# Output projection in other PSUM banks, and one weight remainder later on GpSimd, in a gated cross-attention layer

## The chip, the cores and the metric

The kernel runs on one core of a Trainium2 chip. Its engines are TensorE (PE), VectorE (DVE), ScalarE (ACT), GpSimd (POOL) and SyncE (SP, which issues the DMAs). The metric is the device time of one execution in microseconds.

## The reference

```python
x = x + tanh(g_xattn[0]) * attention(layernorm(x), ctx)      # x: 8 x 56 x 512, ctx: 8 x 1500 x 512
x = x + tanh(g_ffn[0]) * ffn(layernorm(x))

def attention(query, value):          # 32 query heads, 8 key/value heads of 128
    q, k, v = query @ wq / sqrt(128), value @ wk, value @ wv
    probs = softmax(q k^T)            # 4 query heads share one k and v
    return (probs @ v) @ wo           # wo: 4096 x 512

def ffn(x):                           # hidden size 1376, each weight tiled 4 times, rank-2 LoRA at half scale
    return linear2(silu(linear1(x)) * linear3(x))
```

All in float32.

## The kernel before

A float32 number is split in two parts of type fp32r, a high one (a copy that rounds, on ACT) and a low one, the remainder (a subtraction, on GpSimd or VectorE). A product is then three matmuls into the same PSUM bank, high by high, high by low, low by high, issued by `three` (lines 1062 to 1064). The tiles are named `..._hi` and `..._lo`; `qo` holds queries and later attention outputs.

The attention is 64 steps: 2 groups of key/value heads, 8 batches, 4 heads of a group (called p). A step s works on 4 query heads by 56 tokens (R = 224 columns) against 1500 context tokens in 12 chunks of 125. On TensorE, in `body`, the round of step s computes the keys of step s + 1 (`k_use`), on even p the values of two heads (`values`, 12 chunks through the ring of four banks 2 to 5), the scores of step s + 1 (`scores`, two chunks to a bank, banks 0 to 5) and then weighs the values with the probabilities of step s (`weigh`, bank 7, 24 matmuls, line 1152 with 448 columns and 1154 with 224). VectorE takes the maximum of the scores (L821 to L846), subtracts it in three thirds of four chunks each (L853, `sub_done`), ACT takes the exponential (L613) and its high part (L618), GpSimd the low part (L469, `p_lo_done`). ACT's `take_w` copies the weighed result out of its bank (L607, `w_taken`), GpSimd's `add_w` adds its two halves (L475), and VectorE's `out_use` multiplies by the inverse sums into `qo` (L909, `w_done`).

The last batch of the second group (LAST) ends differently. Steps 62 (p = 2) and 63 (p = 3) are its last. After the weighing of step 62 the output projection's first block is done by `project_all(0)`, ahead of the weighing of step 63, whose probabilities are not there yet. The projection has 8 blocks of 4 heads, `project_all(0)` to `(6)` and a last one written out. Each is 4 tiles of 112 tokens (t), each tile 4 heads by three matmuls of 512 columns, so 48 matmuls; the four tiles stay in PSUM banks 0 to 3 and add up over the blocks. These banks hold step 63's scores until they are subtracted, hence the wait on `sub_done`:

```python
                for t in range(NT):
                    if k == 0 and t % BANKC == 0:
                        pe.wait_ge(sub_done, STEPS * KUSES - 2 + t // BANKC)
```

A block needs its weights in two parts (`hi_part` on ACT, L546; `lo_part` on GpSimd, L431; both read the staged float32 copy, 128 x 2048) and its attention outputs in two parts (`split_out`: ACT's L622, and then GpSimd's L500 for block 0, VectorE's L917 for the others, 128 x 1792). Blocks 0 and 1 have their high parts between value chunks of step 62's round, after chunk 8 and after chunk 11 (L649), and their remainders on GpSimd one behind the other (L502). ACT then waits for `out_use` of step 61, does `split_out(1)`, then `take_w(62)`, then the exponentials of step 63 (L664 to L670). SP loads the next block's weights when a remainder has emptied a half of the staging (L398), and between them reloads saved outputs (L405). Every engine works through its instructions in the written order; a wait holds all behind it.

Behind the projection the second layer norm reads the four tiles (L1002), TensorE transposes the rows into the banks `LN_BANKS`, and the feed-forward part computes its 12 hidden chunks in pairs of banks `H_BANKS`.

Of the kernel before, what the change touches and what calls it, by code (L numbers as in the profile page):

```python
# [31 lines left out]
TT = 112  # L32
# [9 lines left out]
KUSES = 3  # L42
# [9 lines left out]
BANKC = 2  # L52
# [5 lines left out]
W4 = NF * HEADS4 * D  # L58
# [9 lines left out]
END = LN_USES + Q_USES  # L68
STEPS = G * B * PAIRS
K_BANKS = (6, 7, 6)  # L70
W_BANK, LAST_BANK = 7, 6
V_BANKS = (2, 3, 4, 5)


LN_BANKS = (6, 4, 5, 0, 7)
LN2_ORDER = (NF, *range(NF))
H_BANKS = ((1, 2), (3, 0), (4, 5))
T13_BANK, T2_BANK = 7, 6


# [45 lines left out]
def flamingo_kernel(nc, x, ctx, gx, gf, wq, wk, wv, wo, w1, w3, w2, a13, a2, b13, b2, out, q_dram, o_dram):  # L126
    es = ExitStack()
    with es:
# [293 lines left out]
        def _(pool):  # L422
# [49 lines left out]
            def add_w(s):  # L472

                pool.wait_ge(w_taken, s + 2)
                nc.gpsimd.tensor_tensor(w_sb[:, 0:R], w_sb[:, 0:R], w_sb[:, R:2 * R], ALU.add).then_inc(w_summed, 1)  # L475

            def body(it, g, b, then):
                for p in range(PAIRS):
                    s = it * PAIRS + p
                    if p < 3:  # L480
                        split_q(s + 1, b, p + 1)
                    elif then == NEXT_BATCH:
                        split_q(s + 1, b + 1, 0)
                    elif then == NEXT_GROUP:
                        split_q(s + 1, 0, 0)
                    if p == 3 and then == LAST:
                        add_w(s - 1)
                    probs_lo(s)
                    if p == 2 and then == NEXT_BATCH:
                        for q in range(PARTS):  # L490
                            ctx_lo(b * PARTS + (L_LOOP[g] + q), PART_SLOT[q], q)
                    elif p == 2 and then == NEXT_GROUP:
                        lo_part(L_SWITCH, SLOT[L_SWITCH], W4, wk_hi[:, :], wk_lo[:, :])
                        for q in range(PARTS):
                            ctx_lo(L_SWITCH + 1 + q, SLOT[L_SWITCH + 1 + q], q)
                    elif p == 3 and then == NEXT_GROUP:
                        lo_part(L_SWITCH + 1 + PARTS, SLOT[L_SWITCH + 1 + PARTS], W4, wv_hi[:, :], wv_lo[:, :])
                    if p == 2 and then == LAST:
                        pool.wait_ge(ot_hi_ready, 1)
                        nc.gpsimd.tensor_tensor(ot_lo[0], qo[:, head_cols(0)], ot_hi[0].bitcast(F32),  # L500
                                                ALU.subtract).then_inc(ot0_ready, 1)
                        for k in range(2):  # L502
                            lo_part(L_WO + k, SLOT[L_WO + k], W4, wo_hi[k], wo_lo[k])
                    else:
                        add_w(s)

# [29 lines left out]
        def _(act):  # L536
# [87 lines left out]
            def body(it, g, b, then):  # L624
                for p in range(PAIRS):
                    s = it * PAIRS + p
                    if p < 3:
                        split_q(b, p + 1, g == 1)
                    elif then == NEXT_BATCH:
                        split_q(b + 1, 0, g == 1)  # L630
                    else:
                        split_q(0, 0, True)
                    for j in range(KUSES):
                        k_hi_use(s + 1, j)
                        exp_use(s, j)
                        probs_hi(s, j)
                    if p == 3 and then == NEXT_GROUP:
                        hi_part(L_SWITCH + 1 + PARTS, W4, wv_hi[:, :])
                    if p % 2 == 1:
                        take_w(s)  # L640
                        continue
                    if p == 2 and then == NEXT_GROUP:
                        hi_part(L_SWITCH, W4, wk_hi[:, :])
                    for c in range(NCH):
                        v_hi_use(it * 2 + p // 2, c)
                        if p == 2 and then == LAST:
                            if c == 3:
                                split_out(0)
                            elif c in (8, 11):  # L649
                                hi_part(L_WO + c // 11, W4, wo_hi[c // 11])  # L650
                        if p == 0 or c % CPP != CPP - 1 or then == LAST:
                            continue
                        q = c // CPP
                        if then == NEXT_BATCH:
                            hi_part(L_LOOP[g] + q, NF * PW, part(cx_hi, q), later=b)
                        else:
                            hi_part(L_SWITCH + 1 + q, NF * PW, part(cx_hi, q))
                    if p == 2 and then == LAST:
                        break
                    take_w(s)  # L660
                if then != LAST:
                    return
                s = it * PAIRS + 3
                act.wait_ge(w_done, s)  # L664
                split_out(1)
                take_w(s - 1)
                for j in range(KUSES):
                    exp_use(s, j)
                    probs_hi(s, j)
                take_w(s, LAST_BANK)  # L670
# [82 lines left out]
        def _(dve):  # L753
# [245 lines left out]
            for t in range(NT):  # L999
                dve.wait_ge(x_loaded[t], 2 * 16)  # L1000
                dve.wait_ge(y_full, t + 1)
                nc.vector.scalar_tensor_tensor(x_t[:, t, :], banks[0:TT, t, :], tgate[0:TT, 0:1], x_t[:, t, :],  # L1002
                                               ALU.mult, ALU.add).then_inc(x1_ready, 1)
                dve.wait_ge(x1_ready, t + 1)
                variance(1, t)
                if t >= 1:
                    row_sums(t - 1)
                normalise_rows(1, t)
# [50 lines left out]
        def _(pe):  # L1059
# [98 lines left out]
            def project(k, j, t):  # L1158

                c = slice(j * TOK + t * TT, j * TOK + (t + 1) * TT)  # L1160
                wh, wl = w4(wo_hi[k % 2]), w4(wo_lo[k % 2])
                return three(banks[0:TT, t, :], ot_hi[k % 2][:, c], ot_lo[k % 2][:, c], wh[:, j, :], wl[:, j, :],
                             k == 0 and j == 0, k == NG4 - 1 and j == HEADS4 - 1)

            def project_all(k):

                pe.wait_ge(split_done, L_WO + k + 1)
                if k > 0:
                    pe.wait_ge(ot_ready, k)
                else:  # L1170
                    pe.wait_ge(ot0_ready, 1)
                for t in range(NT):
                    if k == 0 and t % BANKC == 0:
                        pe.wait_ge(sub_done, STEPS * KUSES - 2 + t // BANKC)
                    for j in range(HEADS4):
                        ins = project(k, j, t)
                ins.then_inc(blk_used, 1)
# [180 lines left out]
```

## Time and profile before

| | us |
|---|---|
| median of 3 runs | 1833.8 (1833.78 to 1834.19) |
| profiled execution, its own time | 1833.63 |
| its span, from the first to the last instruction | 1831.6 |
| TensorE busy in the span | 1789.5 |
| VectorE, ACT, GpSimd busy | 1333.4, 857.9, 833.1 |
| mean granted clock of TensorE | 0.992 of full |

The span is what the trace covers; the 2.0 us of the execution's own time beyond it lie around it. Busy times of matmuls overlap a little, as a matmul's row lasts until its results are out, while the next one has begun; starts are the safer numbers. All times of rows are in microseconds from the span's start.

### The profile page before, as it was taken

Reading aid. Unit: us, or ns where it says so; the run is one execution under the profiler, and the core shown is the slowest. Engines: PE = TensorE matmul, PEld = TensorE weight load, DVE = VectorE, ACT = ScalarE, POOL = GpSimd, SP = SyncE. Lnnn points to the kernel's source line nnn. Section 1 sums busy time; section 2 is a strip of 40 time slices with the busy share of each in tenths; the row PEclk is TensorE's granted clock in tenths of the full one; section 3 lists DMA queues with packets and bytes.
Section 4 is the critical chain, followed back from the end, with each engine's and each line's share of the span. In section 5 each row is a group of like instructions: output and inputs, shape, how many; then the busy total and the mean of one; then the engine's idle time right before and its main releaser. Section 6 shows DMA issues by size and latency. Waiting matters only on the chain.

```text
span 1831.6 us, 31570 instructions
## 1 busy us (share of the span) xinstructions
PE 1789.5 (98%) x11740; PEld 1639.8 (90%) x11740; DVE 1333.4 (73%) x2404; ACT 857.9 (47%) x1314; POOL 833.1 (45%) x462
## 2 busy tenths in 40 slices
PE   7999999999999999999999999999999999998987
PEld 6889999999999999998999999999999999996765
DVE  2257777877777877777877787777787777777566
ACT  3445545354545454545545453545453545444332
POOL 3424435263636263635635253636253635345452
PEclk9999999999999999999999999999999999998998
DMA  4610102010102020102322020202010100102410
GB/s 155 242 46 18 51 0 67 0 67 0 67 0 67 0 67 0 28 29 88 113 86 68 0 67 0 67 0 67 0 67 0 39 28 22 46 1 86 158 62 20
DMA packets 21816, 91.26 MB, mean 50 GB/s; under 512 B 2947, under 2 KB 2947, under 8 KB 19213
## 3 DMA queue, kind: packets, MB, share of 16 engines
q1 hardware_dynamic: 21773, 90.67, 14.4%
q8 instruction: 29, 0.48, 0.1%
q14 instruction: 14, 0.11, 0.0%
HBM read 82.40 MB, written 8.26 MB: 49 GB/s over the span
## 4 chain that ended last, share of the span: by engine, by line
PE 91%; DVE 5%; ACT 2%; DMA 1%; POOL 1%; issue 1%; SPq 0%; DVEq 0%; ACTq 0%
PE banks L1062 26%; PE banks L1063 26%; PE banks L1064 26%; PE banks L1152 9%; PE banks L1154 4%; DMA stage<-ctx 1%; POOL wk_lo L431 1%; DVE mx L821 0%; DVE wv_lo L917 0%; DMA stage<-wq 0%; DVE qs_lo L1020 0%; DVE qo L1043 0%; DVE qo L909 0%; DVE p_sb L1038 0%; ACT qs_hi L722 0%
## 5 line engine op out<-in xcount | busy, mean ns | idle before, releaser
L469 POOL TENSOR_TENSOR pt<-p_sb,pt 125x896 fp32r<-125x896 f32 x192 | 418.9, 2182 | 331.9 <-ACT pt L618 331.9
L1062 PE MATMUL banks<-wv_hi,cx_hi 128*125 128x256 f32 x1536 | 430.7, 280 | 1.6 <-DVE v_lo L813 1.6
L1063 PE MATMUL banks<-wv_lo,cx_hi 128*125 128x256 f32 x1536 | 430.7, 280 | 0.0
L1064 PE MATMUL banks<-wv_hi,cx_lo 128*125 128x256 f32 x1536 | 430.1, 280 | 0.0
L1062 PE MATMUL banks<-cx_hi,wk_hi 128*128 128x500 f32 (+1 forms) x832 | 327.3, 393 | 9.3 <-DVE p_sb L853 8.2
L1063 PE MATMUL banks<-cx_lo,wk_hi 128*128 128x500 f32 (+1 forms) x832 | 325.4, 391 | 0.0
L1064 PE MATMUL banks<-cx_hi,wk_lo 128*128 128x500 f32 (+1 forms) x832 | 325.0, 391 | 0.0
L431 POOL TENSOR_TENSOR cx_lo<-stage,cx_hi 128x1000 fp32r<-128x1000 f32 (+2 forms) x105 | 266.4, 2557 | 59.4 <-ACT cx_hi L546 49.9
L1062 PEld LDWEIGHTS banks<-wv_hi,cx_hi 128*125 128x125 f32 x1536 | 285.1, 186 | 3.4 <-DVE v_lo L813 2.2
L1063 PEld LDWEIGHTS banks<-wv_lo,cx_hi 128*125 128x125 f32 x1536 | 284.7, 185 | 1.3
L1064 PEld LDWEIGHTS banks<-wv_hi,cx_lo 128*125 128x125 f32 x1536 | 284.7, 185 | 0.0
L475 POOL TENSOR_TENSOR w_sb<-w_sb 128x224 f32<-128x224 f32 x64 | 42.6, 666 | 490.3 <-ACT w_sb L607 490.3
L807 DVE TENSOR_TENSOR k_lo<-banks,k_hi 128x500 fp32r<-128x500 f32 x192 | 129.1, 672 | 165.6 <-ACT k_hi L587 163.6
L1152 PE MATMUL banks<-pt,v_hi 125*128 125x448 f32 x768 | 244.4, 375 | 0.0
L593 ACT ACTIVATE v_hi<-banks 125x256 fp32r<-125x256 f32 x384 | 141.5, 383 | 219.3 <-PE banks L1064 212.1
L813 DVE TENSOR_TENSOR v_lo<-banks,v_hi 125x256 fp32r<-125x256 f32 x384 | 153.2, 420 | 122.8 <-ACT v_hi L593 120.4
L821 DVE TENSOR_REDUCE mx<-banks 125x224 f32<-125x1792 f32 (+1 forms) x128 | 196.6, 1536 | 44.5 <-PE banks L1064 44.5
L613 ACT ACTIVATE p_sb<-p_sb 125x896 f32<-125x896 f32 x192 | 182.0, 948 | 69.7 <-DVE p_sb L853 69.7
L607 ACT ACTIVATE w_sb<-banks 128x448 f32<-128x448 f32 x64 | 34.8, 544 | 382.9 <-PE banks L1154 382.9
L1062 PE MATMUL banks<-qs_hi,k_hi 128*125 128x224 f32 x768 | 209.3, 273 | 0.0
L1063 PE MATMUL banks<-qs_lo,k_hi 128*125 128x224 f32 x768 | 208.8, 272 | 0.0
L1064 PE MATMUL banks<-qs_hi,k_lo 128*125 128x224 f32 x768 | 208.6, 272 | 0.0
(149 smaller groups left out, 3405.3 us busy)
## 6 DMA issues: line engine op xcount, KB each, us to landing
stage<-ctx SPq DMA_DIRECT2D x96, 500.0 KB, 4.4
stage<-wq SPq DMA_DIRECT2D x8, 1024.0 KB
stage<-wo SPq DMA_DIRECT2D x8, 1024.0 KB
q_dram<-qo SPq DMA_DIRECT2D x4, 896.0 KB, 7.3
o_dram<-qo SPq DMA_DIRECT2D x4, 896.0 KB, 4.7
qo<-q_dram SPq DMA_DIRECT2D x4, 896.0 KB, 4.7
qo<-o_dram SPq DMA_DIRECT2D x4, 896.0 KB, 5.3
stage<-wk SPq DMA_DIRECT2D x2, 1024.0 KB
```

Of the source, the lines that this page charges most:

```text
L431: nc.gpsimd.tensor_tensor(lo, staging(slot, rows, width), hi.bitcast(F32), ALU.subtract).then_inc(split_done, 1)
L469: nc.gpsimd.tensor_tensor(third_of(pt_lo, j), third(j), third_of(pt_hi, j).bitcast(F32), ALU.subtract).then_inc(p_lo_done, 1)
L593: nc.scalar.activation(vh[0:CH, c, :], banks[0:CH, V_BANKS[c % len(V_BANKS)], 0:VW], copy).then_inc(v_hi_done, 1)
L613: nc.scalar.activation(own, own, ACT.Exp).then_inc(exp_done, 1)
L807: nc.vector.tensor_tensor(k_lo[:, c], banks[:, K_BANKS[q], 0:KW], k_hi[:, c].bitcast(F32), ALU.subtract).then_inc(k_done, 1)
L813: nc.vector.tensor_tensor(vl[0:CH, c, :], banks[0:CH, V_BANKS[c % len(V_BANKS)], 0:VW], vh[0:CH, c, :].bitcast(F32), ALU.subtract).then_in ...
L821: nc.vector.tensor_reduce(mx[0:CH, own], score[:, j0:j1, :, :].rearrange("p j c r -> p r j c"), AX.XY, ALU.max).then_inc(max_step, 1)
L1062: nc.tensor.matmul(dst, ah, bh, start=first, stop=False)
L1063: nc.tensor.matmul(dst, ah, bl, start=False, stop=False)
L1064: return nc.tensor.matmul(dst, al, bh, start=False, stop=last)
L1152: nc.tensor.matmul(banks[:, bank, 0:2 * R], vh[0:CH, c, i], pt_both[0:CH, c, :], start=c == 0, stop=False)
L1154: ins = nc.tensor.matmul(banks[:, bank, 0:R], vl[0:CH, c, i], pt_hi[0:CH, c, :], start=False, stop=c == NCH - 1)
```

## The change

- The four token tiles of the output projection go to banks 6, 7, 0, 2 (`Y_BANKS`) instead of 0, 1, 2, 3. Tile 0 waits for no subtraction, tile 1 for `take_w(62)`, which empties bank 7, tile 2 for the first third of step 63's subtraction (banks 0 and 1), tile 3 for the second third. Step 63 is weighed in bank 1 instead of 6.
- The second layer norm's transposes (`LN_BANKS`) and the hidden chunks (`H_BANKS`) get other banks to fit.
- GpSimd's remainder of weight block 1 moves behind `add_w(62)`, ahead of the low parts of step 63's probabilities.
- ACT's high part of weight block 0 moves from behind value chunk 8 to behind chunk 6, and `take_w(62)` from behind `split_out(1)` to ahead of it.

```diff
-W_BANK, LAST_BANK = 7, 6
+W_BANK, LAST_BANK = 7, 1
...
-LN_BANKS = (6, 4, 5, 0, 7)
+LN_BANKS = (1, 4, 5, 6, 3)
+Y_BANKS = (6, 7, 0, 2)
...
-H_BANKS = ((1, 2), (3, 0), (4, 5))
+H_BANKS = ((0, 2), (1, 3), (4, 5))
...
                     if p == 3 and then == LAST:
                         add_w(s - 1)
+                        lo_part(L_WO + 1, SLOT[L_WO + 1], W4, wo_hi[1], wo_lo[1])
                     probs_lo(s)
...
-                        for k in range(2):
-                            lo_part(L_WO + k, SLOT[L_WO + k], W4, wo_hi[k], wo_lo[k])
+                        lo_part(L_WO, SLOT[L_WO], W4, wo_hi[0], wo_lo[0])
...
-                            elif c in (8, 11):
+                            elif c in (6, 11):
                                 hi_part(L_WO + c // 11, W4, wo_hi[c // 11])
...
                 s = it * PAIRS + 3
+                take_w(s - 1)
                 act.wait_ge(w_done, s)
                 split_out(1)
-                take_w(s - 1)
...
-                nc.vector.scalar_tensor_tensor(x_t[:, t, :], banks[0:TT, t, :], tgate[0:TT, 0:1], x_t[:, t, :],
+                nc.vector.scalar_tensor_tensor(x_t[:, t, :], banks[0:TT, Y_BANKS[t], :], tgate[0:TT, 0:1], x_t[:, t, :],
...
-                return three(banks[0:TT, t, :], ot_hi[k % 2][:, c], ot_lo[k % 2][:, c], wh[:, j, :], wl[:, j, :],
+                return three(banks[0:TT, Y_BANKS[t], :], ot_hi[k % 2][:, c], ot_lo[k % 2][:, c], wh[:, j, :], wl[:, j, :],
...
                 for t in range(NT):
-                    if k == 0 and t % BANKC == 0:
-                        pe.wait_ge(sub_done, STEPS * KUSES - 2 + t // BANKC)
+                    if k == 0 and t == 1:
+                        pe.wait_ge(w_taken, STEPS)
+                    elif k == 0 and t >= 2:
+                        pe.wait_ge(sub_done, STEPS * KUSES - (4 - t))
```

How GpSimd's instructions stand from the split of block 0's outputs to the low parts of step 63's probabilities, before (`cx_lo` holds the weight remainders, `pt` the probabilities):

```order
L500 TENSOR_TENSOR wk_lo<-qo,wk_hi 128x1792 [waits ot_hi_ready]
L431 TENSOR_TENSOR cx_lo<-stage,cx_hi 128x2048 [waits split_hi] x2
L475 TENSOR_TENSOR w_sb<-w_sb 128x224 [waits w_taken]
L469 TENSOR_TENSOR pt<-p_sb,pt 125x4x224 [waits p_hi_done] x3
L475 TENSOR_TENSOR w_sb<-w_sb 128x224 [waits w_taken]
```

and now (the lines' numbers are one or two higher in the changed kernel):

```order
L502 TENSOR_TENSOR wk_lo<-qo,wk_hi 128x1792 [waits ot_hi_ready]
L432 TENSOR_TENSOR cx_lo<-stage,cx_hi 128x2048 [waits split_hi]
L476 TENSOR_TENSOR w_sb<-w_sb 128x224 [waits w_taken]
L432 TENSOR_TENSOR cx_lo<-stage,cx_hi 128x2048 [waits split_hi]
L470 TENSOR_TENSOR pt<-p_sb,pt 125x4x224 [waits p_hi_done] x3
L476 TENSOR_TENSOR w_sb<-w_sb 128x224 [waits w_taken]
```

One of the two remainders has moved behind the addition.

ACT's instructions from value chunk 0 of step 62's round to the first exponential of step 63, before:

```order
L593 ACTIVATE v_hi<-banks 125x256 [waits v_full] x4
L622 ACTIVATE wk_hi<-qo 128x1792
L593 ACTIVATE v_hi<-banks 125x256 [waits v_full] x5
L546 ACTIVATE cx_hi<-stage 128x2048 [waits staged0]
L593 ACTIVATE v_hi<-banks 125x256 [waits v_full] x3
L546 ACTIVATE cx_hi<-stage 128x2048 [waits staged1]
L622 ACTIVATE wv_hi<-qo 128x1792 [waits w_done]
L607 ACTIVATE w_sb<-banks 128x448 [waits w_done,w_full]
L613 ACTIVATE p_sb<-p_sb 125x896 [waits sub_done]
```

and now:

```order
L594 ACTIVATE v_hi<-banks 125x256 [waits v_full] x4
L623 ACTIVATE wk_hi<-qo 128x1792
L594 ACTIVATE v_hi<-banks 125x256 [waits v_full] x3
L547 ACTIVATE cx_hi<-stage 128x2048 [waits staged0]
L594 ACTIVATE v_hi<-banks 125x256 [waits v_full] x5
L547 ACTIVATE cx_hi<-stage 128x2048 [waits staged1]
L608 ACTIVATE w_sb<-banks 128x448 [waits w_done,w_full]
L623 ACTIVATE wv_hi<-qo 128x1792 [waits w_done]
L614 ACTIVATE p_sb<-p_sb 125x896 [waits sub_done]
```

The first weight block's high part stands two value chunks earlier, and `take_w(62)` ahead of the split of block 1's outputs.

## Rows read from the trace of the kernel before

**Rows 1.** The page, part 1: busy time, share of the span and instructions
```profile
PE 1789.5 (98%) x11740; PEld 1639.8 (90%) x11740; DVE 1333.4 (73%) x2404; ACT 857.9 (47%) x1314; POOL 833.1 (45%) x462
```
**Rows 2.** TensorE's timeline: start us, us, engine, line, operation, out<-in [idle before <-releaser]
```profile
1655.23 0.27 PE L1064 MATMUL banks<-qs_hi,k_lo 128*125 128x224 f32 x1
...
1660.32 0.26 PE L1154 MATMUL banks<-pt,v_lo 125*128 125x224 f32 x1
...
1668.80 0.74 PE L1062 MATMUL banks<-cx_hi,wk_hi 128*112 128x512 f32 x1 [8.23 <-DVE p_sb L853]
...
1673.90 0.40 PE L1062 MATMUL banks<-cx_hi,wk_hi 128*112 128x512 f32 x1
...
1682.23 0.37 PE L1152 MATMUL banks<-pt,v_hi 125*128 125x448 f32 x1
...
1685.99 0.40 PE L1062 MATMUL banks<-cx_hi,wv_hi 128*112 128x512 f32 x1
...
1696.86 0.39 PE L1064 MATMUL banks<-cx_hi,wv_lo 128*112 128x512 f32 x1
```
**Rows 3.** A window: PE, PEld, DVE, ACT, POOL busy, granted clock, DMA share, GB/s
```profile
1668.80:1682.40 13.60, 13.60 (x49) 10.15 (x50) 13.27 (x18) 5.65 (x6) 8.21 (x3) 0.82 0.20 69
```
**Rows 4.** VectorE's timeline, end of the attention
```profile
1653.68 6.90 DVE L909 TENSOR_TENSOR qo<-w_sb,rinv 128x224 f32<-128x224 f32 x1
...
1660.50 2.01 DVE L821 TENSOR_REDUCE mx<-banks 125x224 f32<-125x1792 f32 x1
...
1667.56 3.09 DVE L853 TENSOR_TENSOR p_sb<-banks,turned 125x896 f32<-125x896 f32 x3
...
1670.87 3.97 DVE L917 TENSOR_TENSOR wv_lo<-qo,wv_hi 128x1792 fp32r<-128x1792 f32 x1
...
1681.74 0.65 DVE L903 STREAM_TRANSPOSE rinv<-turned 128x448 f32<-128x448 f32 x1
```
**Rows 5.** GpSimd's timeline, end of the attention
```profile
1650.95 9.37 POOL L431 TENSOR_TENSOR cx_lo<-stage,cx_hi 128x2048 fp32r<-128x2048 f32 x2 [3.22 <-ACT cx_hi L546]
...
1670.79 8.21 POOL L469 TENSOR_TENSOR pt<-p_sb,pt 125x896 fp32r<-125x896 f32 x3 [7.33 <-ACT pt L618]
...
1686.81 0.67 POOL L475 TENSOR_TENSOR w_sb<-w_sb 128x224 f32<-128x224 f32 x1 [7.81 <-ACT w_sb L607]
...
1690.63 4.69 POOL L431 TENSOR_TENSOR cx_lo<-stage,cx_hi 128x2048 fp32r<-128x2048 f32 x1 [2.13 <-ACT cx_hi L546]
```
**Rows 6.** ACT's timeline, end of the attention
```profile
1645.85 0.39 ACT L593 ACTIVATE v_hi<-banks 125x256 fp32r<-125x256 f32 x1 [1.02 <-PE banks L1064]
...
1648.97 1.91 ACT L546 ACTIVATE cx_hi<-stage 128x2048 fp32r<-128x2048 f32 x1
...
1660.61 1.70 ACT L622 ACTIVATE wv_hi<-qo 128x1792 fp32r<-128x1792 f32 x1 [5.50 <-DVE qo L909]
...
1671.59 1.05 ACT L618 ACTIVATE pt<-p_sb 125x896 fp32r<-125x896 f32 x1
...
1686.19 0.55 ACT L607 ACTIVATE w_sb<-banks 128x448 f32<-128x448 f32 x1 [11.64 <-PE banks L1154]
```
**Rows 7.** SP's timeline: the loads of weight blocks 0 and 1
```profile
1559.11 0.82 SPq L329 DMA_DIRECT2D stage<-wo  x2
```
**Rows 8.** VectorE's and GpSimd's timelines, at output blocks 2 and 7
```profile
1692.18 5.03 DVE L917 TENSOR_TENSOR wk_lo<-qo,wk_hi 128x1792 fp32r<-128x1792 f32 x1 [4.27 <-ACT wk_hi L622]
...
1745.65 8.22 DVE L917 TENSOR_TENSOR wv_lo<-qo,wv_hi 128x1792 fp32r<-128x1792 f32 x1 [6.10 <-ACT wv_hi L622]
...
1744.10 7.89 POOL L431 TENSOR_TENSOR cx_lo<-stage,cx_hi 128x2048 fp32r<-128x2048 f32 x2 [6.43 <-ACT cx_hi L546]
```
**Rows 9.** VectorE's and GpSimd's timelines, step 61's subtraction
```profile
1615.81 2.08 DVE L853 TENSOR_TENSOR p_sb<-banks,turned 125x896 f32<-125x896 f32 x2
...
1617.17 2.17 POOL L469 TENSOR_TENSOR pt<-p_sb,pt 125x896 fp32r<-125x896 f32 x1 [3.43 <-ACT pt L618]
```
## The prediction

> **What bounds the kernel now.** I read the page's busy shares first: the reader is to see that TensorE works 98% of the span [rows 1], so a gain must come from its few pauses or slow stretches. TensorE's timeline over the end of the attention shows the largest pause [rows 2]. The last matmul of step 62's weighing, of 224 columns, starts at 1660.32 and occupies it for 0.10 (0.231 for 512 columns, below), so TensorE is free at 1660.42; the first output matmul starts at 1668.80, released by L853, step 63's score subtraction. Behind the pause the matmuls come slowly: 12 from 1668.80 to 1673.90, 0.425 us apiece, where the 47 intervals from 1685.99 to 1696.86 give 0.2313. The window that begins there has a granted clock of 0.82 [rows 3]: the 1.2 GHz level first, after idling, then 2.4 GHz.
>
> Why was the subtraction late? VectorE's timeline says it [rows 4]: out_use of step 61 (L909), a 128x224 multiply, stands there for 6.90 us, to 1660.58, and only then does step 63's maximum (L821) start. Its scores were there long before: the 24th score matmul, which completes the first four banks, starts at 1655.23 and takes 0.27 [rows 2]. GpSimd meanwhile ran two weight remainders (L431) back to back, 1650.95 to 1660.32 [rows 5]; L909 ended 0.26 behind them. Both engines read two SBUF operands there, and one held the other up.
>
> **The change part by part.** It adds no work; operations and waits move.
>
> *First block.* ACT's high part moves from behind value chunk 8 to behind chunk 6, whose copy ends at 1646.24: it starts near 1646.2 instead of 1648.97 [rows 6]. Its data were asked for at 1559.11 [rows 7], so no DMA decides. GpSimd's remainder ends 2.8 earlier, near 1652.9. The second remainder no longer stands behind it, and L909 at 1653.68 finds GpSimd idle: about 0.38 instead of 6.90. ACT's 1.91 in a new place is covered by the ring of four value banks: chunk 7, computed at about 1647.2, is copied at 1648.1, 0.8 late, and TensorE needs its bank four chunks on, after 1651. I cost that at nothing; without the cover it would be 0.8.
>
> *Maximum and subtraction.* L821 now waits for scores alone: 1655.54. From its start to the first subtraction took 1667.56 - 1660.50 = 7.06 [rows 4], so subtraction starts at 1662.60. Three took 3.09, so its thirds end at about 1663.7, 1664.7 and 1665.7.
>
> *Output block 0.* Tile 0 (bank 6) waits for no subtraction, and its other waits, the first remainder (1652.9) and the first split output, are over by 1660.42. Tile 1 (bank 7) needs take_w(62), which now goes ahead of split_out(1) on ACT. Take_w(63) started at 1686.19, 0.20 behind the time TensorE was free [rows 2, 6]; so here 1660.62, done 1661.2. A tile is 12 x 0.2313 = 2.78: tile 1 is due at 1663.20 (2.0 to spare), tile 2 at 1665.97 against 1663.7 (2.3 to spare), tile 3 at 1668.75. No pause, so no slow clock: the block runs 1660.42 to 1671.52, 48 x 0.2313 = 11.10. Before, it ended at 1682.23. Gain 10.71, of which 8.38 pause and 2.33 slow matmuls.
>
> *Weighing of step 63.* It needs the low parts of the probabilities, and ahead of them on GpSimd now stands the second remainder. add_w starts 0.62 behind take_w (1686.81 - 1686.19 [rows 5, 6]) at 1661.24 and lasts 0.67; the remainder (4.69, as at 1690.63) runs 1661.9 to 1666.6. On ACT split_out(1), 1.70 [rows 6], ends at 1662.8, ahead of the first exponential. The second third's high part was ready at 1671.59 + 1.05 = 1672.64, 5.08 behind the start of the subtractions; now 1667.7, the others 1.9 to each side of it, 1665.8 and 1669.6. All lie ahead of GpSimd, which then works without a gap: three low parts of 2.17 end at 1668.7, 1670.9 and 1673.0. The weighing (12 chunks in 3.76, 1682.23 to 1685.99) asks for them at 1671.52, 1672.77 and 1674.03. The tightest has 1.0 to spare: zero, and up to 1.1 if VectorE's work gets between.
>
> *VectorE behind GpSimd.* From 1665.7 out_use(62) waits beside the remainder, and split_out(1)'s L917 behind it. Who gets the turn between two GpSimd operations the trace leaves open. L909 waited across both L431, and L917 at 1745.65 across two others, 8.22 long [rows 8]. But L917 at 1670.87 came in behind the first L469: it took 3.97, 1.88 of it its own, and the three L469 took 8.21 for 6.5 of work [rows 4, 5]. What differs there: GpSimd's next operand was ready 0.3 before its first operation ended (1672.64 against 1672.96). Here the margins are 0.8 to 1.4, so I take the value of the two that waited: VectorE enters at 1673.0, L909 ends at 1673.25, L917 at 1675.1. Output block 1 wants it at 1675.28: zero, by a hair.
>
> The Trainium skill ("SBUF — State Buffer", section "Who interferes with whom") says that whoever issues first gets the shared pair of ports for the whole instruction. By that rule L909 would enter at 1666.6 and the gain would be 9.6; L909 in rows 4 and L917 in rows 8 speak against it here, the L917 at 1670.87 for it.
>
> *What comes later from that.* Row sums and their chain took 7.55 from L917's end, 1674.84, to 1682.39 [rows 4]; now they end at 1682.65, while GpSimd's third remainder, moved up by 10.71, runs 1679.9 to 1684.6. So out_use(63) ends 0.26 behind that, at 1684.87, and L917 for block 2, which before ended 1.89 behind the remainder (1692.18 + 5.03 against 1695.32 [rows 5, 8]), ends 0.25 later than a pure shift. TensorE waited for it before: 0.25 lost.
>
> *The rest.* SP loads the fourth block behind the second remainder: issued at 1666.6 instead of 1660.4. ACT reads it behind output block 1, at 1686.4, 19.8 later. Behind it in SP's queue stands a load of saved outputs that waits for L917 at 1675.1 (before 1674.84), used three blocks later: zero. The new banks of the second layer norm and the hidden chunks keep every wait, and no row shows a price for one bank against another: zero, bounded by 0.3 either way, about the spacing of one matmul. All behind block 1 hangs on TensorE's progress and shifts as a whole.
>
> Sum: -10.71 + 0.25 = -10.46 on the profiled execution's 1833.63, 1823.2; the runs' median, 1833.8, is 0.17 above it: 1823.4.
>
> **The rivals.**
> (a) VectorE gets its turns in between, as at 1670.87. The last low part slips by 0.26 + 1.88 to 1675.1; the weighing waits 0.25 at its second third and 0.85 at its last; the later 0.25 isn't lost. Gain 9.6: 1824.2.
> (b) The remainder also holds the subtraction. L853 reads PSUM and one SBUF tile; two of them beside the L469 of 1617.17 took 2.08, no longer each than in rows 4 [rows 9], which speaks against. If it did, the first third would end near 1667.7, tile 2 would wait 1.7, the low parts would cost 0.7: gain about 8.2, 1825.6.
> (c) It doesn't do what it says: tile 0 stays held as long as before by another of its waits. The first remainder couldn't end later than its old 1655.6, and no row shows another; 1833.8.
> (d) Slower: the clock. If a pause at tile 2, as in (b), put TensorE on the 1.2 GHz level and it stayed there, each matmul would cost 0.194 more. That decides from 54 matmuls on, a block and six; over blocks 0 and 1, 96 of them, it costs 18.6 and gives 1842. For it: TensorE did fall while idle here. Against: it was back after 12 matmuls, and I find no pause ahead of tile 2.
>
> **How the numbers follow.** Forecast 0.57, (a) 0.25, (b) 0.07, (c) 0.02, (d) 0.02, and 0.07 for mixtures and things unseen, mostly gains of 5 to 10. The range goes from 1 below the forecast (the banks' 0.3, the 0.25 not lost, the runs' scatter of 0.4) to just past (b): 1822.4 to 1826.0. A measurement of this kernel tells 0.2%, 3.7 us, from no change; forecast, (a) and (b) lie beyond it. Faster 0.95, same 0.02, slower 0.03.
>
> **What would show it.** Right: no pause of TensorE between step 62's weighing and block 0, granted clock 1.00 there, L909 of step 61 near 0.38, L821 at 1655.5, step 63's weighing 11.1 behind the end of the one before. L909 of step 62 over 7 us long is the forecast's lock; two short waits inside the weighing are (a). Wrong: L853 over 1.3 apiece, a pause at tile 2, late value chunks, or an idle stretch ahead of a later block over 0.5 longer than before.

## The result and the profile after

The changed kernel takes 1823.6 us (median of 6 runs, 1822.44 to 1824.8), the kernel before on the same chip 1834.09 (6 runs, 1833.78 to 1835.2): 10.5 us less, a ratio of 0.9944 with a 95% interval of 0.9933 to 0.9955. The forecast was 1823.4. The profiled execution took 1824.4, its span is 1822.4.

TensorE's timeline of the changed kernel, at the four seams that the prediction worked out (its line numbers are one or two higher than those of the kernel before):

```profile
1661.15 0.26 PE L1155 MATMUL banks<-pt,v_lo 125*128 125x224 f32 x1
1661.25 0.39 PE L1063 MATMUL banks<-cx_hi,wk_hi 128*112 128x512 f32 x1
...
1672.33 0.37 PE L1153 MATMUL banks<-pt,v_hi 125*128 125x448 f32 x1
...
1675.99 0.27 PE L1155 MATMUL banks<-pt,v_lo 125*128 125x224 f32 x1
1676.18 0.46 PE L1063 MATMUL banks<-cx_hi,wv_hi 128*112 128x512 f32 x1
...
1687.79 0.46 PE L1063 MATMUL banks<-cx_hi,wk_hi 128*112 128x512 f32 x1 [0.30 <-DVE wk_lo L918]
```

The pause of 8.4 us [rows 2] is gone: the last matmul of step 62's weighing and the first of output block 0 are 0.10 apart. The window over block 0 (PE, PEld, DVE, ACT, POOL busy, granted clock, DMA share, GB/s) has a clock of 1.00, where the one of before had 0.82 [rows 3]:

```profile
1661.25:1672.30 11.05, 11.05 (x50) 8.37 (x49) 10.72 (x13) 7.86 (x8) 10.23 (x5) 1.00 0.28 96
```

VectorE's timeline, beside [rows 4]:

```profile
1654.51 0.38 DVE L910 TENSOR_TENSOR qo<-w_sb,rinv 128x224 f32<-128x224 f32 x1
1656.37 2.02 DVE L822 TENSOR_REDUCE mx<-banks 125x224 f32<-125x1792 f32 x1 [1.48 <-PE banks L1065]
...
1663.47 3.09 DVE L854 TENSOR_TENSOR p_sb<-banks,turned 125x896 f32<-125x896 f32 x3
1666.48 7.61 DVE L910 TENSOR_TENSOR qo<-w_sb,rinv 128x224 f32<-128x224 f32 x1
1674.02 2.01 DVE L918 TENSOR_TENSOR wv_lo<-qo,wv_hi 128x1792 fp32r<-128x1792 f32 x1
...
1683.69 2.02 DVE L910 TENSOR_TENSOR qo<-w_sb,rinv 128x224 f32<-128x224 f32 x1
1685.63 2.01 DVE L918 TENSOR_TENSOR wk_lo<-qo,wk_hi 128x1792 fp32r<-128x1792 f32 x1
```

The 6.90 us of step 61's multiply have become 0.38, and the maximum (L822) waits for the scores alone. But the long wait has not left the engine: step 62's multiply now stands for 7.61 us, behind the moved remainder and the three low parts, as GpSimd's timeline shows (L432 is the remainder, L470 the low parts; beside [rows 5]):

```profile
1648.95 4.74 POOL L432 TENSOR_TENSOR cx_lo<-stage,cx_hi 128x2048 fp32r<-128x2048 f32 x1 [0.39 <-ACT cx_hi L547]
...
1662.69 4.77 POOL L432 TENSOR_TENSOR cx_lo<-stage,cx_hi 128x2048 fp32r<-128x2048 f32 x1
1667.41 6.43 POOL L470 TENSOR_TENSOR pt<-p_sb,pt 125x896 fp32r<-125x896 f32 x3
...
1680.74 4.71 POOL L432 TENSOR_TENSOR cx_lo<-stage,cx_hi 128x2048 fp32r<-128x2048 f32 x1 [2.14 <-ACT cx_hi L547]
```

It costs nearly nothing there, as nobody waits for it but L918 of block 1, which ends at 1676.03, and block 1 starts at 1676.18.

The two traces differ by up to a microsecond before the change's place: TensorE is free of step 62's weighing at 1660.42 before and at 1661.25 after. That comes from elsewhere: near 1640, ahead of the first operation that moves, the same VectorE operation already stands 0.80 later (L813 at 1640.08 before, L814 at 1640.88 now). So the sections are compared from that time on. "Release" is the end of step 62's weighing, "block 2" the first matmul of output block 2:

| kernel | release | block 0 | weighing 63 | block 1 | block 2 | release to block 2 | block 2 to the span's end |
|---|---|---|---|---|---|---|---|
| before | 1660.42 | 1668.80 | 1682.23 | 1685.99 | 1697.35 | 36.93 | 134.25 |
| changed | 1661.25 | 1661.25 | 1672.33 | 1676.18 | 1687.79 | 26.54 | 134.61 |

The section is 10.39 us shorter, and the forecast for it was 10.46. The span is only 9.2 shorter, because 0.83 was lost before the release and 0.36 behind block 2. Both stretches scatter by more than that between executions of the same instructions: in e9, e10 and e12 below, which have the changed kernel's code up to there, the release lies at 1660.25, 1659.99 and 1660.38, and for the stretch behind block 2 see the last section.

### The profile page after: what moved, and what is told of

It reads as the page before. It is cut to its first block, busy times and chain, and to the rows that moved or that the text cites. A ratio compares the mean times of both kernels' runs of the same rounds, so it can differ in the third digit from the quotient of the medians.

```text
span 1822.4 us, 31570 instructions
## 1 busy us (share of the span) xinstructions
PE 1788.4 (98%) x11740; PEld 1638.8 (90%) x11740; DVE 1330.8 (73%) x2404; ACT 858.6 (47%) x1314; POOL 831.8 (46%) x462
## 4 chain that ended last, share of the span: by engine, by line
PE 90%; DVE 5%; ACT 2%; DMA 1%; POOL 1%; issue 1%; SPq 0%; DVEq 0%; ACTq 0%
PE banks L1063 26%; PE banks L1064 26%; PE banks L1065 26%; PE banks L1153 9%; PE banks L1155 4%; DMA stage<-ctx 1%; DVE wv_lo L918 1%; DVE qo L910 1%; POOL wk_lo L432 1%; DVE mx L822 0%; DMA stage<-wq 0%; DVE qs_lo L1021 0%; DVE qo L1044 0%; DVE p_sb L1039 0%; ACT qs_hi L723 0%
## 5 line engine op out<-in xcount | busy, mean ns | idle before, releaser
L470 POOL TENSOR_TENSOR pt<-p_sb,pt 125x896 fp32r<-125x896 f32 x192 | 417.6, 2176 | 323.9 <-ACT pt L619 323.9
L432 POOL TENSOR_TENSOR cx_lo<-stage,cx_hi 128x1000 fp32r<-128x1000 f32 (+2 forms) x105 | 266.5, 2562 | 57.4 <-ACT cx_hi L547 48.0
L814 DVE TENSOR_TENSOR v_lo<-banks,v_hi 125x256 fp32r<-125x256 f32 x384 | 153.3, 421 | 122.9 <-ACT v_hi L594 120.4
L822 DVE TENSOR_REDUCE mx<-banks 125x224 f32<-125x1792 f32 (+1 forms) x128 | 196.6, 1536 | 46.0 <-PE banks L1065 46.0
```

The source lines that it names most:

```text
L432: nc.gpsimd.tensor_tensor(lo, staging(slot, rows, width), hi.bitcast(F32), ALU.subtract).then_inc(split_done, 1)
L470: nc.gpsimd.tensor_tensor(third_of(pt_lo, j), third(j), third_of(pt_hi, j).bitcast(F32), ALU.subtract).then_inc(p_lo_done, 1)
L814: nc.vector.tensor_tensor(vl[0:CH, c, :], banks[0:CH, V_BANKS[c % len(V_BANKS)], 0:VW], vh[0:CH, c, :].bitcast(F32), ALU.subtract).then_in ...
L822: nc.vector.tensor_reduce(mx[0:CH, own], score[:, j0:j1, :, :].rearrange("p j c r -> p r j c"), AX.XY, ALU.max).then_inc(max_step, 1)
```

## The experiments

None of them leaves a part of the computation out. All times of parts are read as in the table above; the run's own time scatters by about 1 us to each side. The section does not: in the five traces in which VectorE was held in the same way (the changed kernel and e8 to e11) it took 26.52 to 26.55.

### e1: the new banks alone

The changed kernel with ACT's and GpSimd's old order:

```diff
-                        lo_part(L_WO + 1, SLOT[L_WO + 1], W4, wo_hi[1], wo_lo[1])
...
-                        lo_part(L_WO, SLOT[L_WO], W4, wo_hi[0], wo_lo[0])
+                        for k in range(2):
+                            lo_part(L_WO + k, SLOT[L_WO + k], W4, wo_hi[k], wo_lo[k])
...
-                            elif c in (6, 11):
+                            elif c in (8, 11):
...
-                take_w(s - 1)
                 act.wait_ge(w_done, s)
                 split_out(1)
+                take_w(s - 1)
```

> The new banks and waits of TensorE alone; ACT and GpSimd in their old order. Theory (the lock: L909 of step 61 stands 6.9 us behind two remainders and delays the maximum, the banks only let tiles 0 and 1 run ahead): L909 stays at 6.9, the first third of the subtraction ends at about 1668.7 of the old trace's time, TensorE runs tiles 0 and 1 without a pause and then waits about 2.8 us in front of tile 2; the weighing of step 63 then waits for the low parts (old 1676.9 and 1679.0) and ends 5.7 us earlier than before: 1828.4. Rival 1 (the banks are what matters, the late subtraction is hidden once tile 0 is free): a gain near 10. Rival 2 (the reordering is what matters): within 1 us of before. The clock: if a pause of 2.8 us costs it, tiles 2 and 3 begin at 0.425 per matmul, else 0.231.

Measured: 1828.88 us against 1834.36, ratio 0.9968 (0.9955 to 0.9980); release to block 2 31.38, 5.55 less than before. VectorE's and TensorE's timelines:

```profile
1653.86 6.92 DVE L910 TENSOR_TENSOR qo<-w_sb,rinv 128x224 f32<-128x224 f32 x1
1660.69 2.01 DVE L822 TENSOR_REDUCE mx<-banks 125x224 f32<-125x1792 f32 x1
```

```profile
1665.91 0.40 PE L1065 MATMUL banks<-cx_hi,wk_lo 128*112 128x512 f32 x1
1668.91 0.49 PE L1063 MATMUL banks<-cx_hi,wk_hi 128*112 128x512 f32 x1 [2.61 <-DVE p_sb L854]
```

The multiply stays at 6.92, tiles 0 and 1 run from the release, and tile 2 waits for the subtraction: 2.61 us. Half of the gain is the banks'. Slow matmuls followed this pause too: four came 0.23 to 0.33 apart, the next eight 0.40 to 0.43 (granted clock 0.50 over 1669.90 to 1673.30). They cost nothing more, by this reading, worked out and not tried: block 0 ended at 1676.11, and the weighing behind it had to wait for the last two low parts, which ended at 1677.07 and 1679.18 (the three of them in GpSimd's timeline):

```profile
1671.01 8.17 POOL L470 TENSOR_TENSOR pt<-p_sb,pt 125x896 fp32r<-125x896 f32 x3 [7.33 <-ACT pt L619]
```

### e2: the new order alone

The changed kernel with the old banks and the old waits of TensorE:

```diff
-W_BANK, LAST_BANK = 7, 1
+W_BANK, LAST_BANK = 7, 6
...
-LN_BANKS = (1, 4, 5, 6, 3)
-Y_BANKS = (6, 7, 0, 2)
+LN_BANKS = (6, 4, 5, 0, 7)
+Y_BANKS = (0, 1, 2, 3)
...
-H_BANKS = ((0, 2), (1, 3), (4, 5))
+H_BANKS = ((1, 2), (3, 0), (4, 5))
...
-                    if k == 0 and t == 1:
-                        pe.wait_ge(w_taken, STEPS)
-                    elif k == 0 and t >= 2:
-                        pe.wait_ge(sub_done, STEPS * KUSES - (4 - t))
+                    if k == 0 and t % BANKC == 0:
+                        pe.wait_ge(sub_done, STEPS * KUSES - 2 + t // BANKC)
```

> The new order of ACT and GpSimd alone, with the old banks and waits. Theory: L910 of step 61 takes 0.38, subtraction's first third ends at about 1663.7 of the old trace's time, so the pause ahead of output block 0 shrinks from 8.4 to 3.3 us. If so short a pause leaves TensorE's clock at 2.4 GHz: gain 7.3, 1826.8. If the clock falls as before (2.3 us of slow matmuls): gain 5.0, 1829.1. Rival (the order does nothing without the banks): within 1 us of before.

Measured: 1828.17 against 1834.36, ratio 0.9965 (0.9951 to 0.9979); release to block 2 32.28, 4.65 less. The multiply of step 61 takes 0.38 there, the first third of the subtraction ends 5 us earlier than before, and TensorE still pauses:

```profile
1660.21 0.26 PE L1155 MATMUL banks<-pt,v_lo 125*128 125x224 f32 x1
1663.76 0.74 PE L1063 MATMUL banks<-cx_hi,wk_hi 128*112 128x512 f32 x1 [3.29 <-DVE p_sb L854]
```

```profile
1663.80:1668.90 5.10, 5.10 (x12) 3.71 (x13) 5.10 (x3) 5.00 (x6) 5.10 (x3) 0.50 0.28 61
```

After 3.29 us of pause the window over the next 12 matmuls has a granted clock of 0.50, the 1.2 GHz level. So the case of 5.0 with the clock lost is the one that came. The two halves, 5.55 and 4.65, make 10.20 together, and both at once 10.39: each takes away its own part of the pause, and of these kernels only those with both have no slow matmuls in block 0.

### e3: one wait in the kernel before

```diff
                         for k in range(2):
+                            if k == 1:
+                                pool.wait_ge(w_done, s + 1)
                             lo_part(L_WO + k, SLOT[L_WO + k], W4, wo_hi[k], wo_lo[k])
```

> The kernel before plus one wait: GpSimd waits for out_use of step 61 ahead of the second weight remainder. Theory of the lock: L909 enters when the first remainder ends (1655.7 in the old trace) and ends at about 1656.0, about 2.3 us long instead of 6.90; maximum at 1656.0, first third 1664.2, pause ahead of block 0 3.8 us; gain 6.9 with the clock kept, 4.6 with the clock lost: 1827.2 or 1829.5. Rival (L909 was late for its own inputs, not for GpSimd's reads): it stays at 6.9 and the wait only delays the remainder: within 1 us of before or slower.

Measured: 1829.3 against 1834.36, ratio 0.9970 (0.9958 to 0.9981); release to block 2 31.40, 5.53 less. VectorE's and GpSimd's timelines:

```profile
1653.36 2.25 DVE L911 TENSOR_TENSOR qo<-w_sb,rinv 128x224 f32<-128x224 f32 x1
1655.54 2.01 DVE L823 TENSOR_REDUCE mx<-banks 125x224 f32<-125x1792 f32 x1
```

```profile
1650.63 4.73 POOL L431 TENSOR_TENSOR cx_lo<-stage,cx_hi 128x2048 fp32r<-128x2048 f32 x1 [3.22 <-ACT cx_hi L548]
1655.69 4.70 POOL L431 TENSOR_TENSOR cx_lo<-stage,cx_hi 128x2048 fp32r<-128x2048 f32 x1 [0.33 <-DVE qo L911]
```

The multiply issues at 1653.36 in the middle of the first remainder (1650.63 to 1655.36) and ends 0.25 behind it, 2.25 long. A wait added to GpSimd made the kernel faster by 5 us, and all seven of its times (1827.2 to 1830.59) lie below all thirteen of the kernel before (1833.44 to 1836.59); that shows the cause of the 6.90, and the rival, that the multiply was late for its own inputs, falls. The gain lies between the two that were expected: 6 slow matmuls followed the pause of 3.59, not 12.

### e4: gaps between GpSimd's operations

The changed kernel, where GpSimd waits for its own last result ahead of each low part of step 63:

```diff
-            def probs_lo(s):
+            def probs_lo(s, last=False):
...
                 for j in range(KUSES):
+                    if last:
+                        if j == 0:
+                            pool.wait_ge(split_done, L_WO + 2)
+                        else:
+                            pool.wait_ge(p_lo_done, s * KUSES + j)
                     pool.wait_ge(p_hi_done, s * KUSES + (j + 1))
...
-                    probs_lo(s)
+                    probs_lo(s, p == 3 and then == LAST)
```

> The changed kernel, where GpSimd waits for its own previous result ahead of each of the three low parts of step 63, so that it leaves a gap between its operations. Theory (a VectorE instruction with two SBUF operands gets in only when GpSimd's next operation isn't ready): L910 of step 62 enters behind the remainder, about 1.2 us long instead of 7.61; L918 of block 1 enters behind the first low part; the last low part slips by about 2.1, the weighing of step 63 waits about 1 us; later out_use(63) is no longer held: 0.7 to 0.9 us slower than the changed kernel, 1824.4. Rival (the turns don't hang on gaps): L910 stays over 7 us and the time is the changed kernel's.

Measured: 1824.5 against 1834.36, ratio 0.9945 (0.9929 to 0.9962); release to block 2 27.38, 0.84 more than the changed kernel, with a wait of 0.71 in the weighing. The gaps that the waits open between GpSimd's operations are 0.08 each.

```profile
1666.33 1.21 DVE L915 TENSOR_TENSOR qo<-w_sb,rinv 128x224 f32<-128x224 f32 x1
1667.46 3.98 DVE L923 TENSOR_TENSOR wv_lo<-qo,wv_hi 128x1792 fp32r<-128x1792 f32 x1
```

The multiply of step 62 enters behind the remainder, 1.21 long instead of 7.61, and L923 (block 1's low part) behind the first low part. This is the prediction's rival (a), made on purpose, and at its price.

### e5: ACT's two moves undone

```diff
-                            elif c in (6, 11):
+                            elif c in (8, 11):
...
-                take_w(s - 1)
                 act.wait_ge(w_done, s)
                 split_out(1)
+                take_w(s - 1)
```

> The changed kernel with both of ACT's moves undone (high part of weight block 0 after value chunk 8, take_w(62) behind split_out(1)). Theory: GpSimd's first remainder ends near 1656.6 of the changed kernel's trace, so L910 of step 61 takes about 2.3 us instead of 0.38 and the maximum starts 0.4 later; take_w comes at the same time, as split_out(1) is done long before; all of it hidden by over 2 us of slack ahead of tiles 1 and 2: no pause of TensorE, time within 0.3 of the changed kernel, 1823.6. Rival (ACT's moves carry part of the gain): a pause ahead of tile 1 or 2 and 1 us or more lost.

Measured: 1825.4 against 1833.07, ratio 0.9954 (0.9939 to 0.9970); release to block 2 27.27, 0.73 more than the changed kernel. The expectation missed. As expected, step 61's multiply takes 2.25 and no tile waits. But VectorE and GpSimd then show this:

```profile
1665.59 0.88 DVE L910 TENSOR_TENSOR qo<-w_sb,rinv 128x224 f32<-128x224 f32 x1
1666.39 3.99 DVE L918 TENSOR_TENSOR wv_lo<-qo,wv_hi 128x1792 fp32r<-128x1792 f32 x1
```

```profile
1661.50 4.72 POOL L432 TENSOR_TENSOR cx_lo<-stage,cx_hi 128x2048 fp32r<-128x2048 f32 x1
1666.18 8.35 POOL L470 TENSOR_TENSOR pt<-p_sb,pt 125x896 fp32r<-125x896 f32 x3
```

Step 62's multiply gets in behind the remainder (0.88), the low parts take 8.35 in all instead of 6.43, and TensorE waits 0.6 in the weighing: rival (a) again, now without a wait put there. Of ACT's two moves, the trace leaves only the high part's to look at: take_w(62) starts 0.20 behind the release here (1660.25 against 1660.05) and 0.19 in the changed kernel. With the high part later, step 61's multiply is held for 2.25, step 63's subtraction starts 2.54 behind the release instead of 2.22 (1662.59 here, 1663.47 in the changed kernel), and GpSimd's next operand is ready later in the remainder. Whether this is why VectorE got in is the question of the next experiments.

### e8 to e12: what decides the turn

The prediction assumed that VectorE is held where GpSimd's next operand is ready well ahead of the end of its current operation. Call this time the lead, here between the end of ACT's high part and the end of the remainder. It was 0.47 in e5 and 0.83 in the changed kernel. Five kernels move it, or VectorE's request, alone. What they add is used by nobody. They were run once each, with a profile and without timed rounds, so their section is read and not their time. e8 is e5 with a memset on GpSimd ahead of the remainder:

```diff
                         add_w(s - 1)
+                        nc.gpsimd.memset(k_hi[:, 0:470].bitcast(F32), 0.0)
                         lo_part(L_WO + 1, SLOT[L_WO + 1], W4, wo_hi[1], wo_lo[1])
```

> The kernel of e5 (where VectorE got its turn behind the second remainder) plus a memset of 470 columns of GpSimd ahead of that remainder, about 0.45 us. In e5 the next operand of GpSimd was ready 0.47 ahead of the remainder's end; here 0.9. Theory (VectorE is held where GpSimd's next operand is ready more than about half a microsecond ahead): L910 of step 62 over 7 us long, three low parts 6.4 in all, no wait in the weighing of step 63; from TensorE's release to block 2 26.5 us as in the changed kernel. Rival (the old order of ACT decides it): L910 about 1.3 long, 27.3 us.

e9 (two small copies), e11 (one copy of 448 columns) and e12 (two) put work between step 63's first exponential and its high part; e11 is

```diff
                     exp_use(s, j)
+                    if j == 0:
+                        nc.scalar.activation(k_hi[:, 0:448], mx[:, 0:448], copy)
                     probs_hi(s, j)
```

> The changed kernel plus two copies of two columns on ACT between step 63's first exponential and its high part, about 0.4 us, so that the lead of GpSimd's next operand over the end of the remainder falls from 0.83 to about 0.43, while VectorE's request comes at the same time, 3.8 us into the remainder. Theory of the lead: L910 of step 62 enters behind the remainder, 1.2 us long; the weighing of step 63 waits; release to block 2 27.3. Rival (what counts is how late in the remainder VectorE asks: it got in at 4.1 and not at 3.8): L910 stays at 7.6, 26.6.

> Again the changed kernel with ACT's high part delayed, as e9's two small copies ran in the shadow of a wait and took only 0.05 off the lead (0.77). Now one copy of 448 columns, about 0.35 us of delay: lead about 0.47, as in e5, with VectorE's request where it was, 3.8 us into the remainder. Theory of the lead: L910 of step 62 enters behind the remainder, 1.2 us long, and from release to block 2 it takes 27.3. Rival (the old order of ACT in e5 decides otherwise than by the lead): 7.6 long, 26.5.

> The same with two copies of 448 columns: lead about 0.0. Theory of the lead: L910 enters, 1.2 us long, and L918 of block 1 behind the first low part; the low parts slip further: the weighing of step 63 waits up to 1.5, release to block 2 27.3 to 27.8. If it stays at 7.6 even here, a ready operand isn't what holds VectorE, and the theory falls.

e10 delays VectorE's request instead, by a memset ahead of step 62's multiply:

```diff
+                nc.vector.memset(mx[:, :], LOWEST)
                 out_use(s - 1, b, 2, n - 1)
```

> The changed kernel plus a memset of 448 columns on VectorE (0.4 us) ahead of out_use(62), so that its request comes about 4.2 us into the remainder, with GpSimd's lead left at 0.83. Theory of the lead: VectorE is held, L910 about 7.2 us long, 26.6 from release to block 2. Rival of the request's time: it enters behind the remainder, under 1 us long, 27.3.

| kernel | lead | request, from the remainder's start | step 62's multiply | release to block 2 |
|---|---|---|---|---|
| changed | 0.83 | 3.79 | 7.61, held | 26.54 |
| e5 | 0.47 | 4.09 | 0.88, enters | 27.27 |
| e8 (e5 and a memset) | 0.94 | 3.67 | 7.71, held | 26.55 |
| e9 | 0.77 | 3.77 | 7.59, held | 26.54 |
| e10 | 0.79 | 4.25 | 7.10, held | 26.52 |
| e11 | 0.51 | 3.77 | 7.62, held | 26.54 |
| e12 | 0.07 | 3.77 | 1.24, enters | 27.32 |

e9 tested little: its copies ran in the shadow of a wait. e8 and e12 came as the theory of the lead had it, and e10 speaks against the rival that it hangs on how late VectorE asks. e11 came as its rival had it: with 0.51, where about 0.47 was aimed at, VectorE was held. (That rival put the choice on ACT's old order; e8 has the old order and was held as well.) The lead read in ACT's and GpSimd's timelines of e11:

```profile
1665.88 1.02 ACT L619 ACTIVATE pt<-p_sb 125x896 fp32r<-125x896 f32 x1
```

```profile
1662.66 4.75 POOL L432 TENSOR_TENSOR cx_lo<-stage,cx_hi 128x2048 fp32r<-128x2048 f32 x1
```

1665.88 + 1.02 against 1662.66 + 4.75; in e12 it is 1665.52 + 1.00 against 1661.83 + 4.76.

Two other places in the same traces show that the lead isn't the rule. No edit of these kernels touches the first, and only e7's touches the second:

- Near 875 us, in the middle of the attention, VectorE's multiply (L910) asks during one context remainder while the next one's operand has been ready for 1.7 to 1.9 us when the first ends. It got in between the two in all fourteen traces: 1.41 long, 875.13 to 876.54, in the changed kernel. The kernel before has it too: its first remainder ends at 875.50, the next operand is ready at 873.65, a lead of 1.85, and L909 ends 0.26 behind the first. Its row, from VectorE's timeline:

```profile
874.32 1.44 DVE L909 TENSOR_TENSOR qo<-w_sb,rinv 128x224 f32<-128x224 f32 x1
```

- Ahead of the last output block VectorE's low part (L918) asks 1.55 into a weight remainder, and the operand of the feed-forward's remainder, next on GpSimd, is ready 1.97 before the end, in every kernel but e7. Eight traces held it (L917 at 1745.65 [rows 8] is one), and five let it in: e1, e2, e4, e6 and e9. The changed kernel and e1, in ACT's, GpSimd's and VectorE's timelines:

```profile
1735.93 1.34 ACT L547 ACTIVATE cx_hi<-stage 128x1376 fp32r<-128x1376 f32 x1
1734.51 7.90 POOL L432 TENSOR_TENSOR cx_lo<-stage,cx_hi 128x2048 fp32r<-128x2048 f32 x2 [6.43 <-ACT cx_hi L547]
1736.06 8.23 DVE L918 TENSOR_TENSOR wv_lo<-qo,wv_hi 128x1792 fp32r<-128x1792 f32 x1 [6.09 <-ACT wv_hi L623]
```

```profile
1740.10 1.34 ACT L547 ACTIVATE cx_hi<-stage 128x1376 fp32r<-128x1376 f32 x1
1738.68 4.72 POOL L432 TENSOR_TENSOR cx_lo<-stage,cx_hi 128x2048 fp32r<-128x2048 f32 x1 [6.42 <-ACT cx_hi L547]
1740.22 5.06 DVE L918 TENSOR_TENSOR wv_lo<-qo,wv_hi 128x1792 fp32r<-128x1792 f32 x1 [6.09 <-ACT wv_hi L623]
```

In the first L918 ends 1.88 behind both remainders, in the second 1.88 behind the first remainder alone.

At the seams between two GpSimd operations without a gap at the end of the attention, the traces agree on this much: with a lead of 0.47 or less VectorE was let in at all eight such seams (0.31 at the L917 of 1670.87 [rows 4, 5]); with 0.51 or more it was held in eight traces (the kernel before with 0.58), and let in in one, e5, where the L918 at 1666.39 came in behind the first low part with a lead of 0.84. So a short lead let VectorE in wherever one was seen, and a long one may hold it or not. As each kernel was traced once, it is not shown that e5 and e12 lose their 0.7 us by the edit: another execution of the same kernel may take the other turn. What decides where the lead is long stays open.

### e6 and e7: versions made with this

e6 is the changed kernel with the second remainder in GpSimd's idle time, behind a wait for `out_use(61)`:

```diff
-                        lo_part(L_WO + 1, SLOT[L_WO + 1], W4, wo_hi[1], wo_lo[1])
...
                         lo_part(L_WO, SLOT[L_WO], W4, wo_hi[0], wo_lo[0])
+                        pool.wait_ge(w_done, s + 1)
+                        lo_part(L_WO + 1, SLOT[L_WO + 1], W4, wo_hi[1], wo_lo[1])
```

> The changed kernel, but the second remainder stands ahead of add_w(62), behind a wait for out_use(61). Theory: it runs in GpSimd's idle time (about 1656 to 1660.8), VectorE's out_use(62) meets an idle GpSimd or waits only for one low part, L918 of block 1 for one or two; all three end earlier, out_use(63) isn't held by the third remainder. TensorE has no pause ahead of block 1, and the one ahead of block 2 falls from about 0.5 to 0.3: 0.3 us faster than the changed kernel, not measurable in the time, visible in the trace. Rival: out_use(61) and the wait for it come late and TensorE pauses.

Measured: 1824.15 against 1833.07, ratio 0.9952 (0.9938 to 0.9966); release to block 2 26.48. The multiply of step 62 takes 0.38, but L919 gets its turn between two low parts, and the 0.3 expected shrinks to 0.06.

e7 adds, in short: ACT does block 2's high part and split ahead of `take_w(63)`, GpSimd its remainder ahead of `add_w(63)`, and GpSimd waits for block 7's low part before the feed-forward's remainder:

```diff
+                act.wait_ge(blk_used, 1)
+                hi_part(L_WO + 2, W4, wo_hi[0])
+                act.wait_ge(w_done, STEPS)
+                split_out(2)
                 take_w(s, LAST_BANK)
...
+                        if p == 3 and then == LAST:
+                            lo_part(L_WO + 2, SLOT[L_WO + 2], W4, wo_hi[0], wo_lo[0])
                         add_w(s)
...
+            pool.wait_ge(ot_ready, NG4 - 1)
             lo_part(L_FFN, SLOT[L_FFN], HID, w1h, w1l)
```

> As the one before, and besides: ACT's high part and split of block 2 stand ahead of take_w(63), GpSimd's remainder of block 2 ahead of add_w(63), and GpSimd waits for block 7's low part on VectorE before the remainder of the feed-forward weight. Theory: the pause ahead of block 2 (0.5) goes, and VectorE's L918 of block 7 takes about 5.0 instead of 8.2 so that the pause of 0.8 ahead of the last block goes too: 1.3 us faster than the changed kernel, 1822.3. Rival: a remainder of the feed-forward part comes late and the hidden chunks wait: the 0.8 is given back, 1823.

Measured: 1822.42 against 1833.07, ratio 0.9944 (0.9930 to 0.9957); release to block 2 26.19, block 2 to the end 133.97. In the trace that is 0.35 and 0.64 less than the changed kernel, 1.0 of the 1.3 expected. Only the 0.35 can be put down to the edit. TensorE's wait of 0.83 for L918 ahead of the last block is no longer there, but it is missing as well in the five traces above that let L918 in without this edit, and e4 took 133.72 behind block 2. The run times can't tell it from the changed kernel: the ratios' intervals overlap almost wholly.

## Why the prediction was right

- **The cause of the old pause** (two remainders hold step 61's multiply): right, and shown by e3, where one wait between them brings the multiply from 6.90 to 2.25 and the kernel down by 5 us.
- **Block 0 without a pause and without slow matmuls**, 11.10 from release to the weighing of step 63: measured 11.08. Both halves are needed for it (e1, e2).
- **The weighing** at 3.76, with no wait for low parts: 3.85 to block 1's first matmul. The 0.09 is the wait for L918, which ended 0.1 later than worked out. "Zero, by a hair" was a hair too little.
- **The lock's place taken over by step 62's multiply**: forecast until 12.83 behind the release, measured 12.84 (1674.09 against 1661.25). Out_use(63) then ends at 1685.71, 24.46 behind the release, forecast 24.45.
- **The loss of 0.25 ahead of block 2**: from block 1 to block 2 it takes 11.61, before 11.36.
- **The reason given for the turn**, the lead, does not hold as a rule, so the lock came as forecast in part by luck: the prediction took "the value of the two that waited", and one of those two, L917 at 1745.65, is the operation that five other traces let in. It rightly called this open and put 0.25 on (a). The price of (a) was right, a gain smaller by about 0.85: 0.84 in e4 and 0.73 in e5, which would still have been inside the range. ACT's two moves were costed at nothing for their own cover, which was right; what they do to the lead wasn't seen.
- **Who gets the turn.** VectorE asked at 1666.48, and yet GpSimd's low part went ahead of it, whose operand was ready only at 1665.59 + 1.04 = 1666.63 in ACT's timeline. In e11 the two are 0.47 apart (1666.43 against 1666.90), with the same outcome. That speaks against the rule of the Trainium skill ("SBUF — State Buffer", section "Who interferes with whom") that whoever issues first gets the shared pair of ports, by which the gain would have been 9.6. The L918 ahead of the last block, which asked before the next operand was ready in all thirteen traces and was held in eight, speaks against it too. The row of ACT in the changed kernel:

```profile
1665.59 1.04 ACT L619 ACTIVATE pt<-p_sb 125x896 fp32r<-125x896 f32 x1
```

- **Rivals (b), (c), (d)**: the subtraction's thirds took 3.09 beside the remainder, as before; tile 0 was held by nothing; no matmul of blocks 0 and 1 ran on the lower level.

## What to carry to other kernels

An instruction of VectorE with two SBUF operands can stand for as long as GpSimd has work whose operands are ready, not for one operation only, and the same instructions can go one way in one trace and the other in another (L918 ahead of the last block). Look for a short one with a long row (0.38 turned 6.90) and count what GpSimd has queued. Put such stretches of GpSimd where VectorE's next result isn't on TensorE's path, or open a gap with a wait, which costs GpSimd almost nothing and here gained 5 us. And where a stall is cut in two by two edits, look at what either alone leaves: here both remaining pauses, 2.61 and 3.29 us, were still followed by matmuls at the lower clock.

## What wasn't expected of the hardware

- Pauses much shorter than the old one took TensorE's clock down as well: after waits of 2.61, 3.29 and 3.59 us (e1, e2, e3) 8, 12 and 6 output matmuls came about 0.43 apart instead of 0.23, with a granted clock of 0.50 over 1669.90 to 1673.30, 1663.80 to 1668.90 and 1663.90 to 1666.40. After the shortest, four matmuls still came at nearly the fast spacing first.
- The stretch behind block 2, equal in all kernels but e7, took from 133.7 to 136.0 us. Two things differ there without an edit: the wait of 0.83 ahead of the last block, and the wide matmuls (448 and 512 columns) from 1680 on that came at the slow spacing, 0.37 and 0.43 apart: 21 and 22 in e3 and e5, with 135.7 and 136.0, against 14 in the changed kernel and 13 in the one before. That is why the time of a run says less than the section's.
- With equal leads of 1.97 and equal requests, L918 ahead of the last block was held across two GpSimd operations in eight traces and across one in five.
